# A graph layer and a routed FFN on one core: VectorE's order around the first expert slot, the place of one group of transposes, and the order of the feature products

## The edit

Five places in program order change; no arithmetic is added or dropped. ScalarE makes the high part of slot 0's rows ahead of the fourth high weight part. VectorE takes the norms of group 1 ahead of the low part of row pair 0; it makes the low part of slot 0's rows inside the turn of the last tile but one, ahead of the wait for that tile's square root, and the fourth low weight part inside the last turn, ahead of the last square root. The five steps of `pick` of the last two tiles are divided around `hidden`, so that the low hidden part comes after the first two. TensorE multiplies all four high-row products of a feature tile first and waits for the low rows only ahead of the last two. In slot 1, TensorE transposes the rows of the next slot between the fourth and fifth of the eight chunks of the second layer, where they stood ahead of the first.

```diff
@@ -750,8 +750,8 @@
                 root(T - 2)
                 high_w(0, 2, 1)
                 tail(T - 4, 0, T // RING - 1)
+                high_z(0, SLOT)
                 high_w(0, 3, 1)
-                high_z(0, SLOT)
                 act.wait_ge(acc_done, T)
                 high_w(1, 0, 2)
                 act.wait_ge(b_in[0], 32)
@@ -848,8 +848,8 @@
                     moments(t)
                 dve.wait_ge(gw_split, 1)
                 dve.tensor_tensor(gw_lo[:], gw_raw[:], gw_hi[:], ALU.subtract).then_inc(gw_split, 1)
+                norms(1)
                 rows_low(0)
-                norms(1)
                 for t in range(4, 8):
                     moments(t)
                 norms(2)
@@ -973,6 +973,9 @@
                         low(i + 2, b, 1, k + 1)
                     elif i == T - 2:
                         low_w(0, 2, 0)
+                        low_z(0, SLOT)
+                    else:
+                        low_w(0, 3, 0)
 
                     dve.wait_ge(std_ready, i + 1)
                     dve.reciprocal(sm[:, 5:6], sm[:, 4:5]).then_inc(dve_own, 1)
@@ -1137,8 +1140,6 @@
                     turn(i, i % RING, T // RING - 1, lows=i < T - 2)
                     if i == T - 3:
                         low_w(0, 0, 0)
-                    if i == T - 2:
-                        low_z(0, SLOT)
 
                 def placed(i):
                     for step in range(2):
@@ -1149,15 +1150,20 @@
                         pick(i, i % 2, step)
 
                 placed(T - 3)
-                low_w(0, 3, 0)
                 hidden(0, 0, SLOT)
-                picked(T - 2)
+                for step in range(2):
+                    pick(T - 2, T % 2, step)
                 hidden(0, 1, SLOT)
+                for step in range(2, 5):
+                    pick(T - 2, T % 2, step)
                 low_w(1, 0, 1)
                 placed(T - 2)
                 hidden(0, 2, SLOT)
-                picked(T - 1)
+                for step in range(2):
+                    pick(T - 1, 1 - T % 2, step)
                 hidden(0, 3, SLOT)
+                for step in range(2, 5):
+                    pick(T - 1, 1 - T % 2, step)
                 placed(T - 1)
                 low_w(1, 1, 1)
                 low_z(1, SLOT)
@@ -1210,16 +1216,21 @@
                 def features(p, j):
 
                     if j == 0:
-                        pe.wait_ge(ht_lo, p + 1)
+                        pe.wait_ge(ht_hi, p + 1)
                         if p >= 2:
                             pe.wait_ge(g_done, p - 1)
                     o = fresh[p % 2][:, j, :]
-                    terms = []
+                    at = [slice(j * D + c * P, j * D + c * P + P) for c in range(DC)]
                     for c in range(DC):
-                        at = slice(j * D + c * P, j * D + c * P + P)
-                        hi, lo = row_split(p, 0)[:, at], row_split(p, 1)[:, at]
-                        terms += [(o, hi, gw_hi[:, c, :]), (o, hi, gw_lo[:, c, :]), (o, lo, gw_hi[:, c, :])]
-                    return products(o, terms)
+                        hi = row_split(p, 0)[:, at[c]]
+                        pe.matmul(o, hi, gw_hi[:, c, :], start=(c == 0), stop=False, skip_group_check=True)
+                        pe.matmul(o, hi, gw_lo[:, c, :], start=False, stop=False, skip_group_check=True)
+                    if j == 0:
+                        pe.wait_ge(ht_lo, p + 1)
+                    for c in range(DC):
+                        last = pe.matmul(o, row_split(p, 1)[:, at[c]], gw_hi[:, c, :], start=False, stop=(c == DC - 1),
+                                         skip_group_check=True)
+                    return last
 
                 spin(3)
                 rows_t(0)
@@ -1393,10 +1404,14 @@
                         else:
                             pe.wait_ge(hid_relu, RELUS[-1] * (s - 1) + RELUS[q])
                         hidden(s, q, v, n)
-                    transpose_slot(s + 1, 1 - b, next_rows, n // P)
+                    late = FC // 2 if isinstance(s, int) and s == 1 else 0
+                    if not late:
+                        transpose_slot(s + 1, 1 - b, next_rows, n // P)
                     pe.wait_ge(w_lo_ready, 4 * w + 4)
                     pe.wait_ge(y_biased, s)
                     for c in range(FC):
+                        if late and c == late:
+                            transpose_slot(s + 1, 1 - b, next_rows, n // P)
                         last = second(s, c, v, n)
                     last.then_inc(y_ps, 1)
```

## The computation

```python
x = x + gnn(layernorm(x), adj, ...)        # x: 2048 x 256, adj: 2048 x 2048
x = x + ffn(layernorm(x)[None], ...)[0]
# gnn: relu((adj / (adj.sum(1) + 1e-5)) @ h @ W_neigh.T + b_neigh + h @ W_self.T + b_self)
# ffn: 8 experts, the best 2 of each row by softmax(x @ Wg + bg), their shares made to add up to 1,
#      expert e: relu(x @ W1[e] + b1[e]) @ W2[e] + b2[e], with 256 -> 1024 -> 256
```

## The kernel as it stood

| | |
|---|---|
| time, median of 3 runs | 378.27 us (377.96 to 379.42) |
| the profiled execution | 377.85 us, span 376.1 us, mean granted TensorE clock 0.993 of full speed |
| TensorE busy (matmuls) | 357.8 us, 95% of the span |
| VectorE busy | 252.7 us, 67% |
| ScalarE busy | 212.7 us, 57% |
| GpSimd busy | 116.4 us, 31% |
| chain that ended last | TensorE 87%, issue 3%, VectorE 3%, DMA 2%, ScalarE 1% |

### One profiled run, no edit

One profiled execution on the slowest core, in us unless ns is written; L12 is line 12 of the kernel. 1 busy time (PEld: TensorE's weight loads), 2 busy tenths in 40 slices (PEclk: granted clock), 3 DMA queues, 4 the chain that ended last, 5 costly groups with the idle time before them and its releaser, 6 DMA issues.

```text
span 376.1 us, 8647 instructions
## 1 busy us (share of the span) xinstructions
PE 357.8 (95%) x2862; PEld 347.9 (93%) x2862; DVE 252.7 (67%) x702; ACT 212.7 (57%) x492; POOL 116.4 (31%) x120
## 2 busy tenths in 40 slices
PE   4899999999999999989999999999999999999990
PEld 3777999999999998889999999999999999999990
DVE  4897788888888888886977667666675765431110
ACT  4467435445454557864487855677556774345530
POOL 4000000435355352542334313332133321343321
PEclk9999999999999999999999999999999999999997
DMA  7970645656576555357488676675796967942220
GB/s 235 396 240 0 213 138 185 251 177 254 187 236 213 186 177 174 129 162 221 65 197 235 182 166 160 148 186 151 216 322 149 326 187 200 314 88 48 59 43 10
DMA packets 34710, 67.96 MB, mean 181 GB/s; under 512 B 5874, under 2 KB 26484, under 8 KB 31604
## 3 DMA queue, kind: packets, MB, share of 16 engines
q1 hardware_dynamic: 27956, 59.09, 48.4%
q0 software_dynamic: 6720, 8.46, 12.5%
HBM read 51.66 MB, written 16.40 MB: 181 GB/s over the span
## 4 chain that ended last, share of the span: by engine, by line
PE 87%; issue 3%; DVE 3%; DMA 2%; ACT 1%; SPq 0%; POOLq 0%; POOL 0%; DVEq 0%
PE mid L1207 13%; PE far L1207 13%; PE both L1246 9%; PE both L1248 8%; PE both L1247 8%; PE both L1352 8%; PE both L1354 8%; PE both L1353 8%; PE both L1423 3%; PE bank L1291 2%; PE far L1412 2%; PE mid L1412 2%; PE bank L1265 1%; PE both L1201 1%; DVE split L1057 1%
## 5 line engine op out<-in xcount | busy, mean ns | idle before, releaser
L534 POOL DMA_INDIRECT out<-y_c,kept x36 | 59.3, 1647 | 82.0 <-issue 77.4
L508 POOL DMA_INDIRECT rows<-zr,slot_i x32 | 45.8, 1432 | 109.5 <-DVE slot_i L923 104.1
L1246 PE MATMUL both<-split 128*128 128x258 f32 x256 | 76.1, 297 | 0.0
L1352 PE MATMUL both<-split,h_hi 128*128 128x256 f32 x256 | 73.9, 289 | 0.1
L1354 PE MATMUL both<-split,h_lo 128*128 128x256 f32 x256 | 72.2, 282 | 0.0
L1353 PE MATMUL both<-split,h_hi 128*128 128x256 f32 x256 | 72.2, 282 | 0.0
L1248 PE MATMUL both<-split 128*128 128x258 f32 x256 | 72.1, 282 | 0.0
L1247 PE MATMUL both<-split 128*128 128x256 f32 x256 | 72.0, 281 | 0.0
L1086 DVE TENSOR_TENSOR h_lo<-h_raw,h_hi 128x512 fp32r<-128x512 f32 x64 | 44.2, 692 | 16.7 <-ACT h_hi L684 15.4
L581 ACT ACTIVATE split<-adj_raw 128x1024 fp32r<-128x1024 f32 x32 | 33.6, 1057 | 33.1 <-PE both L1248 33.1
L1352 PEld LDWEIGHTS both<-split,h_hi 128*128 128x128 f32 x256 | 48.5, 190 | 0.4 <-DVE h_lo L1086 0.3
(11 more groups left out here) (200 smaller groups left out, 668.7 us busy)
## 6 DMA issues: line engine op xcount, KB each, us to landing
adj_raw<-adj_t SPq DMA_DIRECT2D x16, 1024.0 KB
w_raw<-w SPq DMA_DIRECT2D x32, 512.0 KB
rows<-zeros SPq DMA_DIRECT2D x10, 520.0 KB, 11.2
zg<-rows SPq DMA_DIRECT2D x18, 260.0 KB
out<-x SPq DMA_DIRECT2D x16, 128.0 KB, 1.7
x_sb<-w SPq DMA_DIRECT2D x2, 1024.0 KB
self_sb<-w SPq DMA_DIRECT2D x2, 1024.0 KB, 7.5
w_raw<-w SPq DMA_DIRECT2D x2, 1024.0 KB, 5.3
```

Of the source, the lines that this page charges most:

```text
L508: pool.indirect_dma_start(rows, Rows(slot_i[:, r, c:c + 1], 0), zr[:, r, :], None).then_inc(row_out[r][c], 16)
L534: pool.indirect_dma_start(out, Rows(kept[:, b, j:j + 1], 0), y_c[:, b, j, :], None, bounds_check=N - 1, oob_is_err=False, compute_op=ALU.a ...
L1246: pe.matmul(bank[b][:, 0:G1], hi[:, jj], g_hi[:, j, :], start=(j == 0), stop=False, skip_group_check=True)
L1352: pe.matmul(o, h_hi[:, c, t], w_hi[:, d], start=(c == 0), stop=False, skip_group_check=True)
```

## Expected

The prediction took TensorE, busy 95% of the span, as the bound, so only its few waits could be given back. Features 0.2 plus 1.7 us by slot 1's end made 1.9 us, giving 376.4 us, range 375.3 to 377.5.

## On the chip

New time over old: 0.9955, so close to no change.

The changed kernel takes 375.92 us (median; 375.49 to 376.97) against 378.03 us before (377.27 to 379.42) in the same comparison. The medians are 2.1 us apart (0.56%). The ratio over all the runs, which is not the quotient of the medians, is 0.9955 with a 95% interval of 0.9938 to 0.9971: 0.45%, or 1.7 us less. The profiled execution took 375.82 us with a span of 374.1 us, 2.0 us under the span before. The busy times hardly moved (TensorE 357.64 instead of 357.83 us, VectorE 252.67 in both), so what was taken out is waiting.

What follows compares the result with a forecast made beforehand.

Steps and rivals of the forecast that it cites:

- The three terms of its sum: Features 0.2 us; slot 1 starting about 0.6 us sooner; slot 1 ending about 1.7 us sooner, the slot 0 gain included.
- Features: Feature products: the 0.99 us wait for row pair 1's low part goes, but little lasts; 0.2 us kept.
- Slot 0: Around slot 0's start: the 0.65 us wait goes, VectorE's later work limits the gain; slot 1 starts about 0.6 us sooner.
- the right wait: TensorE's 0.65 us wait ahead of slot 0, to go because the routed rows' low part ends near 142.4 us, not 143.5.
- The step that failed: Ahead of slot 1: VectorE does two low weight parts and the next low rows in turn, ending near 157.9, not 158.5 us.
- Slot 1: Within slot 1: 1.0 us wait for gathered rows goes, about 0.3 us new wait; slot 1 ends about 1.7 us sooner.
- The other side: VectorE's new order delays the last routing and gathered rows by more than the gaps give back: 379.5 us; slower 0.03.

Runs made afterwards that it cites:

- all of the order around slot 0: Kernel before with only ScalarE's high rows, VectorE's low rows, fourth low weight part and divided choice of experts changed; 376.57 us, ratio 0.9965.

## Review

### Why the time came out as forecast, and which terms did not

**The main cause.** TensorE's waits at two places in the middle of the kernel are gone, and a smaller part comes from the features. Making slot 0's high and low rows ahead of the square root starts slot 0 0.81 us sooner; with that move alone the kernel took 376.89 us against 377.84, and with all of the change but that move slot 0 again started 104.85 us behind the first aggregation product, as before (104.87), where the whole change has 104.06. Moving slot 1's transposes into its second layer starts slot 2 0.74 us sooner by itself (376.98 us against 377.84). Up to slot 2 the two moves made singly give 0.84 and 0.74 us, the whole change 1.53 us. In the whole change the share of the early rows is shown by the traces and not by the time: without them slot 2 starts 0.52 us later, but the kernel took 376.16 us, 0.9955 of before, which is the ratio of the whole change too. The features' order is worth about 0.3 us in the trace; its own time, 377.48 us, cannot be told from before. In the two profiles, 0.26 us of an earlier start, 0.23 us of features and 1.53 us up to slot 2 make the 2.0 us by which the span is shorter.

The forecast, 376.4 us within 375.3 to 377.5, was 0.5 us above the 375.92 us measured. It gave a gain over 0.5% and one under it almost even chances (0.50 and 0.47); the measured ratio, 0.45% with an interval of 0.29 to 0.62%, does not decide between them. The three terms of its sum were each off, one of them by an error of addition, and the errors largely cancelled: that the sum came so close is in part luck.

**What bounds the kernel.** The forecast took TensorE's own waits as all that could be given back. That held: behind slot 2 the shift stays as it was to the end, and the busy times hardly changed (TensorE 357.83 us before, 357.64 after).

**Features: 0.2 us forecast, 0.3 us measured.** The forecast gave most of the 1.0 us wait for a low part away again, because the normalised rows of pair 6 would be ready no sooner and their transposes could gain 0.15 us at most. That held. Of the eight kernels, before and the whole change had slower first feature products in their profiles, for a cause that the traces do not show; the other six are three with the old feature order and three with the new one. Counted from TensorE's first product, those rows were ready there after 23.42 to 23.45 us (old) and 23.40 to 23.41 us (new), and their transposes began after 23.56 to 23.60 and 23.46 to 23.47 us: 0.1 us. Even the 1.0 us wait only shrank, to 0.48 to 0.67 us in the three with the new order; behind it TensorE waits for normalised rows (0.26 to 0.27 us, then 0.38 to 0.43), and the features end after 32.63 to 32.65 us in all three. What the term left out is a later low part, that of the products behind pair 6's transposes. Before, in the chain of work that ended last (start us, us, what):

```profile
26.73 2.77 PE mid L1207 x12
29.50 0.44 PE both L1201 x4
29.93 3.04 PE far L1207 x12
```

Twelve products take 2.77 us in one pair and 3.04 in the next: TensorE stood 0.27 us in the second group, for a low part that VectorE had ready only at 29.86 us (29.18 + 0.68). With the high products first that goes too:

```profile
29.05 0.64 PE both L1207 x4
29.70 0.24 PE far L1226
```

from where the next transposes start 2.78 us later, at 32.48. In the same six profiles these transposes begin 27.00 to 27.05 us behind the first product with the old order and 26.70 to 26.72 us with the new one.

**Slot 0: 0.6 us forecast, 0.82 us measured at slot 1's start.** The forecast had the right wait go. It was also near on the next step, that the last normalised rows of the routing would stay at 148.4 us and TensorE would wait 0.25 us for them: they ended at 147.64 us, of which 0.49 us is the earlier aggregation, and TensorE waits 0.17 us. ScalarE's last square root came sooner than that, since it stands behind the first hidden part, which follows TensorE (it ended at 147.15 us before and 145.74 after); but in the whole change VectorE first has to finish the moved 1.2 us weight part, until 146.53. ScalarE's root and VectorE's normalised rows before:

```profile
146.84 0.31 ACT L612 ACTIVATE sm<-mv,eps 128x1 f32<-128x1 f32 x1
...
147.96 0.41 DVE L992 TENSOR_SCALAR zr<-x,mv,sm 128x256 f32<-128x256 f32 x1
```

and after, with the weight part:

```profile
145.43 0.31 ACT L612 ACTIVATE sm<-mv,eps 128x1 f32<-128x1 f32 x1
...
145.31 1.22 DVE L1060 TENSOR_TENSOR split<-w_raw,split 128x1024 fp32r<-128x1024 f32 x1
...
147.23 0.41 DVE L995 TENSOR_SCALAR zr<-x,mv,sm 128x256 f32<-128x256 f32 x1
```

With slot 0's rows alone moved, the normalised rows ended 108.89 us behind the first aggregation product, against 109.63 before and 109.39 in the whole change.

The step that failed is the one that followed: that VectorE's row of work behind the last square root would hold slot 1 back whatever TensorE does, with the low part of slot 1's rows ready near 157.9 us. It was ready at 157.22 (156.54 + 0.68). The wait ahead of slot 1 is indeed for VectorE and has grown to 0.77 us, but it is fixed to a point of TensorE, the last of the products by which the routing ranks the rows (before, then after):

```profile
156.13 0.17 PE L1282 MATMUL far<-mask,upper 128*128 128x8 bf16 x1
```

```profile
154.81 0.17 PE L1293 MATMUL far<-mask,upper 128*128 128x8 bf16 x1
```

```profile
155.01 0.17 DVE L915 TENSOR_TENSOR hot_pos<-hot,far 128x16 f32<-128x16 f32 x1 [0.30 <-PE far L1293]
155.32 0.17 DVE L923 TENSOR_REDUCE slot_i<-hot_pos 128x2 int32<-128x16 f32 x1
155.40 1.22 DVE L1060 TENSOR_TENSOR split<-w_raw,split 128x1024 fp32r<-128x1024 f32 x1
156.54 0.68 DVE L1065 TENSOR_TENSOR zt<-bank,zt 128x512 fp32r<-128x512 f32 x1
```

After, VectorE sits idle 0.30 us until the rank product is there, and then needs four instructions before slot 1 can start. From that product to slot 1's first layer it is 2.47 us after (157.28 - 154.81) and 2.46 us before (158.59 - 156.13), and 2.47 us in all six other kernels that were run; from slot 0's first layer to the product it is 12.50 and 12.52 us. So all that slot 0 starts sooner is passed on to slot 1. The second distance is not fixed in every order: with all of the change but the early rows it is 12.23 us, and slot 1 then starts 0.52 us later than with the whole change where slot 0 starts 0.79 us later. Moving the 1.2 us weight part and dividing the choice of experts, in which the forecast saw part of the gain, are not needed: without them the kernel took 375.95 us. Added to the early rows alone they started slot 1 0.09 us sooner and shortened the wait for gathered rows from 0.91 to 0.76 us, and with the transposes moved TensorE no longer waits there.

**Slot 1: 1.1 us forecast, 0.71 us measured.** The forecast named both effects rightly, a wait of 1.0 us for gathered rows gone and one of about 0.3 us for the first low hidden part new (0.28 measured). But its total for slot 1's end, 1.7 us, is not what its own terms add up to: 0.6 + 1.0 - 0.3 is 1.3, and with the features 1.5 us instead of 1.9. Measured at slot 2's start it was 1.53 us, with the 0.82 us of slot 0 in it. The 0.4 us too much in this step stood against 0.1 us too little in the features and 0.2 in slot 0.

**The other side.** The forecast's way to a slower kernel was a later landing of the gathered rows. Counted from the first aggregation product, TensorE's wait for them ended 0.84 us sooner with slot 0's rows alone moved (125.97 instead of 126.81 us) and 1.09 us sooner with all of the order around slot 0; in the whole change their gather was issued 0.76 us sooner (161.47 - 38.25 against 162.72 - 38.74), and TensorE does not wait for it.

### What to carry to other kernels

Where one engine bounds the kernel, list its waits, and for each ask two things: what the released work does at the next wait, and whether that next wait is tied to a time of another engine or to a point of the bounding engine itself. A wait that is tied to a point of the bounding engine moves along with it, and the gain is kept; one tied to work that runs by itself eats the gain, as the normalised rows of the features did with most of the 1.0 us. When parts of a change are each worth under half a per cent, measure distances between fixed points of the trace beside the total times, and take the first point ahead of everything that the change touches.

### What the runs showed that was not expected

A TensorE wait can cost more than the idle time that its row shows. The wait ahead of slot 0 reads 0.65 us, and without it slot 0 started 0.81 us sooner. In a stream of products the rows overlap: before, two neighbouring ones are

```profile
142.57 0.28 PE L1247 MATMUL both<-split 128*128 128x256 f32 x1
142.69 0.28 PE L1248 MATMUL both<-split 128*128 128x258 f32 x1
```

0.12 us apart and 0.28 us long each. The next could have started at 142.81; it started at 143.61, 0.80 us later, where the idle time is counted from the end of the row, 0.16 us later. After, slot 0's first layer does start 0.12 us behind the last of these products (142.31 and 142.19). The Trainium skill says in "Perfetto Trace Analysis" (Tensor Engine Instruction) that the profiler estimates where a matmul ends, from the instruction's size and an SBUF delay, and does not observe it. The rows here overlap their successors by 0.16 us; where a product really ends, no run here shows.

The start of the kernel varies by more than any one part of the change brings. The first product on TensorE, which waited for a bias load in five of the eight profiles, began between 5.26 us (with the whole change, and with slot 0's rows alone moved) and 6.47 us (with all of the order around slot 0); the first aggregation product began between 37.94 and 39.40 us. Between these two points the three old-order profiles other than before agree within 0.05 us (32.93 to 32.98), and the three new-order ones other than the whole change within 0.02 (32.63 to 32.65). A point inside the features misleads by a little: from the third square root on ScalarE, old and new order differ by 0.37 to 0.45 us (24.73 to 24.79 against 24.34 to 24.36), but the new order reaches that root 0.05 to 0.10 us later in those six profiles (8.29 to 8.30 against 8.20 to 8.24).
